# Splitting a scaled operand in two halves: the low half on GpSimd from a copy in SBUF, in place of VectorE from PSUM

## What was changed

`low` moves from VectorE's loop to GpSimd's, at the head of each even step, ahead of the step's `apply`; in the second projection it moves to the tile with n % 6 = 5. The scaled copy goes to an SBUF tile `ys` with two slots instead of a PSUM bank, and ScalarE now waits for the low half two groups back. VectorE keeps `multiply` and `gather`. The last feed-forward tile's sum is written to `zl`, a slot of `x1`, instead of `zz`, and its statistics use slot 0.

```diff
+        ys = sb("ys", [P, 2, NA, QW])
+        zl = x1[:, 0]
...
-                    if u * NQ + q >= 1:
-                        act.wait_ge(yl_ready, u * NQ + q)
+                    if u * NQ + q >= 2:
+                        act.wait_ge(yl_ready, u * NQ + q - 1)
                     cols = slice(q * QW, (q + 1) * QW)
-                    nc.scalar.activation(b_y[:, :].rearrange("p (a w) -> p a w", w=QW), y[:, u % NG, :, cols], ACT.Copy,
+                    nc.scalar.activation(ys[:, q % 2], y[:, u % NG, :, cols], ACT.Copy,
                                          scale=scale(u)).then_inc(ys_ready, 1)
...
-                def low(u, q):
-                    dve.wait_ge(yh_ready, u * NQ + q + 1)
-                    cols = slice(q * QW, (q + 1) * QW)
-                    dve.wait_ge(ys_ready, u * NQ + q + 1)
-                    nc.vector.tensor_tensor(
-                        yl[u % 2][:, :, cols], b_y[:, :].rearrange("p (a w) -> p a w", w=QW),
-                        yh[u % 2][:, :, cols], ALU.subtract).then_inc(yl_ready, 1)
...
-                        if k % 2 == 0 and u + 1 < NU:
-                            low(u + 1, k // 2)
...
-                dve.wait_ge(oo_ready, k * NB + 1)
                 for h in range(2):
                     sum2_half(k, h)
                     dve.wait_ge(zz_ready, k * 2 + h + 2)
                     for b in (2 * h, 2 * h + 1):
-                        last = nc.vector.bn_stats(bst[:, 1, b, :], zz[:, b, :])
+                        last = nc.vector.bn_stats(bst[:, 0, b, :], zl[:, b, :])
...
             @block.gpsimd
             def _(pool):
+                def low(u, q):
+                    pool.wait_ge(yh_ready, u * NQ + q + 1)
+                    cols = slice(q * QW, (q + 1) * QW)
+                    pool.wait_ge(ys_ready, u * NQ + q + 1)
+                    nc.gpsimd.tensor_tensor(yl[u % 2][:, :, cols], ys[:, q % 2], yh[u % 2][:, :, cols],
+                                            ALU.subtract).then_inc(yl_ready, 1)
...
+                    if n >= NT and (n - NT) % 6 == 5 and 1 <= (n - NT) // 6 <= NQ:
+                        low(0, (n - NT) // 6 - 1)
                 for u in range(NU + 1):
                     for k in range(NA):
+                        if k % 2 == 0 and u + 1 < NU:
+                            low(u + 1, k // 2)
                         if k <= 1 and u >= 1:
                             apply(u - 1, NPAIR - 1 + k)
...
-                pool.wait_ge(oo_ready, (NA - 1) * NB + 1)
-                root(1, 2 * NA, slice(0, 2))
-                root(1, 2 * NA + 1, slice(2, 4))
+                root(0, 2 * NA, slice(0, 2))
+                root(0, 2 * NA + 1, slice(2, 4))
```

More of the change, by code:

```diff
@@ L739, in _ @@
                     act.wait_ge(rstd, 2 * NA + h)
-                    normalise(oo[:, 1], zz, 1, 2 * h, oo_ready)
+                    normalise(oo[:, 1], zl, 0, 2 * h, oo_ready)
                     if h == 0:
-                        normalise(oo[:, 1], zz, 1, 1, oo_ready)
+                        normalise(oo[:, 1], zl, 0, 1, oo_ready)
             @block.vector
@@ L860, in sum2_half @@
                     nc.vector.scalar_tensor_tensor(
-                        out=zz[:, 2 * h:2 * h + 2, :], in0=b_d[h][:, :].rearrange("p (b c) -> p b c", b=2),
+                        out=(zz if k < NA - 1 else zl)[:, 2 * h:2 * h + 2, :], in0=b_d[h][:, :].rearrange("p (b c) -> p b c", b=2),
                         scalar=QS / HS, in1=x1n[:, k % 3, 2 * h:2 * h + 2, :], op0=ALU.mult,
@@ L909, in _ @@
                         factors(1)
-                    if n % 6 == 2 and 1 <= n // 6 <= NQ:
-                        low(0, n // 6 - 1)
                 dve.wait_ge(x_lo, 2 * NT)
@@ L955, in _ @@
                     for b in (2 * h, 2 * h + 1):
-                        last = nc.vector.bn_stats(bst[:, 1, b, :], zz[:, b, :])
+                        last = nc.vector.bn_stats(bst[:, 0, b, :], zl[:, b, :])
                     last.then_inc(stats, 1)
                     dve.wait_ge(stats, 2 * NA + h)
-                    if h == 0:
-                        dve.wait_ge(rstd, 2 * NA - 1)
                     nc.vector.memset(tick[:, 0:1], 0.0)
                     for b in (2 * h, 2 * h + 1):
-                        last = nc.vector.bn_aggr(mv[:, 1, b, :], bst[:, 1, b, :])
+                        last = nc.vector.bn_aggr(mv[:, 0, b, :], bst[:, 0, b, :])
                     last.then_inc(mean_ready, 1)
@@ L966, in _ @@
                 dve.wait_ge(out_done[1], (NA // 2 - 1) * 16)
-                nc.vector.tensor_scalar(oo[:, 1, NB - 1, :], zz[:, NB - 1, :], rs[:, 1, NB - 1:NB], nb[:, 1, NB - 1:NB],
+                nc.vector.tensor_scalar(oo[:, 1, NB - 1, :], zl[:, NB - 1, :], rs[:, 0, NB - 1:NB], nb[:, 0, NB - 1:NB],
                                         ALU.mult, ALU.add).then_inc(oo_last, 1)
```

## What the kernel has to compute

```python
xp = (einsum('btd,de->bte', X, Wp) + bp).reshape(B, T, 4, D)
f  = (pos @ Wf + bf).reshape(T, 3, D)
y  = xp[:, :, 0, :]
for i in range(3):
    conv = irfft(rfft(y, n=2T) * rfft(f[:, i], n=2T))[:T]   # causal convolution along T
    y = conv * xp[:, :, i + 1, :]
x = layernorm(X + y)
h = silu(x @ wg.T) * (x @ wu.T)
out = layernorm(x + h @ wd.T)
```

## Baseline

| | |
|---|---|
| median of 3 runs | 840.88 us (840.73 to 841.27) |
| the profiled execution: its time, its span | 839.26 us, 837.5 us |
| projections and first splits | 0 to about 206 us |
| one unit, from 329.85 us to 360.04 us | 30.19 us |
| busy in it: TensorE, VectorE, ScalarE, GpSimd | 25.44, 20.63, 21.07, 10.35 us |
| granted TensorE clock in it, busy share of DMA | 1.00, 0.76 |
| feed-forward tiles | from about 565 us |

### Profiler output for the unedited kernel

One profiled execution on the slowest core, in us unless ns is written; L12 is line 12 of the kernel. 1 busy time (PEld: TensorE's weight loads), 2 busy tenths in 40 slices (PEclk: granted clock), 3 DMA queues, 4 the chain that ended last, 5 costly groups with the idle time before them and its releaser, 6 DMA issues.

```text
span 837.5 us, 16270 instructions
## 1 busy us (share of the span) xinstructions
PE 756.7 (90%) x6068; PEld 556.2 (66%) x6068; DVE 549.3 (66%) x1092; ACT 497.3 (59%) x976; POOL 419.1 (50%) x483
## 2 busy tenths in 40 slices
PE   6999989998888888888888888888999999999994
PEld 5888878886666666666666666664556656655663
DVE  5787767777666666766666666765656665666544
ACT  4355544443676666767766555435777577667743
POOL 3455535442333333333423333569787777787543
PEclk9999999999999999999999999999999999999997
DMA  8669759998877678777877979501113111310101
GB/s 292 207 202 311 241 202 303 317 322 300 241 217 212 182 221 228 200 200 206 226 211 203 276 205 292 165 27 51 51 51 96 57 51 54 98 51 26 51 28 50
DMA packets 161997, 144.97 MB, mean 173 GB/s; under 512 B 4096, under 2 KB 145408, under 8 KB 161664
## 3 DMA queue, kind: packets, MB, share of 16 engines
q1 hardware_dynamic: 160064, 138.50, 54.5%
q10 hardware_dynamic: 1856, 5.44, 2.0%
HBM read 109.58 MB, written 34.34 MB: 172 GB/s over the span
## 4 chain that ended last, share of the span: by engine, by line
PE 81%; issue 8%; DVE 7%; POOL 2%; ACT 1%; DMA 0%; POOLq 0%; DVEq 0%; ACTq 0%
PE bank L373 21%; PE bank L445 18%; PE bank L427 14%; PE bank L466 9%; PE bank L386 7%; PE bank L407 4%; DVE yl L823 4%; PE bank L409 3%; PE bank L408 3%; DVE prod L790 2%; PE bank L437 1%; POOL x L232 1%; PE bank L504 1%; DVE bst L829 0%; DMA xt<-in_XT 0%
## 5 line engine op out<-in xcount | busy, mean ns | idle before, releaser
L980 POOL TENSOR_TENSOR y<-y,gate 128x512 f32<-128x512 f32 (+1 forms) x108 | 124.1, 1154 | 232.9 <-DVE y L814 221.3
L373 PE MATMUL bank<-wps,xs 128*128 128x512 f32 x768 | 182.0, 396 | 9.0 <-DVE wps L748 6.8
L790 DVE TENSOR_TENSOR prod<-bank,wfx 128x512 f32<-128x512 f32 x180 | 124.4, 691 | 100.1 <-PE bank L386 99.2
L427 PE MATMUL bank<-prod,ei 128*128 128x256 f32 x720 | 186.1, 381 | 0.0
L373 PEld LDWEIGHTS bank<-wps,xs 128*128 128x128 f32 x768 | 144.1, 189 | 41.0 <-POOL xs L1007 10.3
L445 PE MATMUL bank<-xh,wq 128*128 128x512 f16 x384 | 145.6, 379 | 2.0 <-DVE hf L855 1.6
L445 PE MATMUL bank<-xl,wq 128*128 128x512 f16 x384 | 145.5, 379 | 0.0
L1007 POOL TENSOR_TENSOR xs<-xt,xs 128x256 fp32r<-128x256 f32 x128 | 92.8, 741 | 104.6 <-ACT xs L577 104.5
L999 POOL TENSOR_TENSOR hl<-hf,hh 128x512 f16<-128x512 f32 x95 | 109.2, 1158 | 54.1 <-ACT hh L634 53.9
L407 PE MATMUL bank<-yh,toep 128*128 128x64 f16 x768 | 88.3, 193 | 49.0 <-issue 26.7
L427 PEld LDWEIGHTS bank<-prod,ei 128*128 128x128 f32 x720 | 122.8, 190 | 11.5
(11 more groups left out here) (76 smaller groups left out, 1259.5 us busy)
## 6 DMA issues: line engine op xcount, KB each, us to landing
toep<-filter_rows SPq DMA_DIRECT2D x43, 1024.0 KB, 6.8
gate<-gates SPq DMA_DIRECT2D x48, 512.0 KB, 3.6
xt<-in_XT SPq DMA_DIRECT2D x31, 512.0 KB, 5.4
gates<-st SPq DMA_DIRECT2D x24, 512.0 KB, 4.1
gates<-toep SPq DMA_DIRECT2D x24, 512.0 KB, 4.2
xr<-in_X SPq DMA_DIRECT2D x16, 512.0 KB, 4.9
out_x<-oo SPq DMA_DIRECT2D x15, 512.0 KB, 3.2
toep<-filter_rows SPq DMA_DIRECT2D x10, 512.0 KB, 7.2
```

What stands on the lines that cost most here:

```text
L373: mm = pe.matmul(b_proj[n % PBK][:, :], xs[:, n % XSS, hx, k, :], wps[:, hw, k, p * 512:(p + 1) * 512], start=(k == 0 and q == 0), stop=(k ...
L427: mm = pe.matmul(b_out[m % 2][:, half * W:(half + 1) * W], ei[:, h, e0 * P:(e0 + 1) * P], prod[:, n % 3, h, :], start=(h == 0), stop=(h == 1))
L790: nc.vector.tensor_tensor(prod[:, n % 3].rearrange("p r (c b) -> p r c b", b=NB), b_state[:, 0:W].rearrange("p (c b) -> p c b", b=NB).unsq ...
L980: nc.gpsimd.tensor_tensor(y[:, u % NG, a:a + count, :], y[:, u % NG, a:a + count, :], gate[:, a:a + count, :], ALU.mult).then_inc(gated, 1)
```

## A guess before measuring

The prediction took the GpSimd loop (3.22 us a pair) and TensorE's work (3.18) as bounds and chose 3.30. From 840.9 us it took 42 for eleven units and 3 for the tail, adding 2 for filter loads: 798, range 788 to 818.

## Timing with the edit

The kernel now needs 6.5% less time.

The kernel after takes 786.86 us (median of 4 runs, 784.78 to 788.53), the kernel before 841.08 us (840.73 to 841.42): ratio 0.9354, 95% interval 0.9329 to 0.9379, so 54.2 us or 6.5% less. The profiled execution has a span of 783.0 us, against 837.5.

What follows compares the result with a forecast made beforehand.

Steps and rivals of the forecast that it cites:

- Moving it to GpSimd takes 0.68 us off the path: Before each Toeplitz group: the low half, queued behind VectorE's product, runs 339.66 to 340.34 us; moving it removes that time.
- The loop through GpSimd: Per step pair: gather, gate multiplication, subtraction and handing over total 4.05 us, so the period can't fall below 3.22 us.
- the 0.83 us of the prediction: TensorE wants the low half one period plus 0.83 us, the readout, after the start of an even product.
- TensorE's own work: Per step pair in the eleven units: TensorE's 25.4 us busy per unit, over 8, asks for 3.18 us.
- a gap of about 0.5: Before each Toeplitz group in the eleven units: one gap of about 0.5 us holds TensorE's missing time.
- I take 3.30: Period chosen for a step pair, above bounds of 3.22 and 3.18 us; a unit falls to 26.4 us.
- the 2 us kept back for filter loads: Whole kernel: 2 us added back to 796 us for filter loads, giving 798 us.
- about 0.87, which I take as enough: In the eleven units: DMA rises from 0.76 busy to about 0.87, taken as enough.
- keep their time: Projections: bound by TensorE, so their time stays the same.
- The tail, 3 us: Kernel's end: last sum starts near 825.7 instead of 829.45 us, but ScalarE is busy to 829.4; about 3 us gained.
- The way to slower: Strided subtraction on GpSimd takes 2.0 us, not 1.2: period 4.02, unit 32.2, kernel 860 us; slower overall had chance 0.05.

## Review

### Why the prediction missed, and what made the kernel faster

The prediction was 798 us with a range of 788 to 818; the kernel takes 786.86, just under it. The direction was right, and so was the mechanism, that the low half was late because it queued behind the product; the saving was sized too small.

**The main cause of the measured outcome** is the place, in an engine's program order, of the subtraction that makes the low half. Before, it stood on VectorE behind the even step's product, and that product had to wait for state matmuls that the subtraction doesn't need; it ended at 340.34 us, and TensorE, done with its readout at 339.89, got its next weights at 340.42. Such a wait came in every step pair. With only those two statements exchanged, in the kernel before, on the same engine and from the same PSUM bank, the kernel took 784.28 us instead of 840.52 (ratio 0.9324), a unit 24.76 us instead of 30.19. This is 56.2 us, more than the 54.2 of the whole change, and nothing had moved to GpSimd. By the Trainium skill (PSUM — Partial Sum Buffer, "Engine vs sequencer instructions"), the queues of ScalarE, VectorE and GpSimd are strictly first in, first out. The trace agrees: the subtraction began at 339.66, as the product of 339.06 to 339.75 ended, though the high half that it reads was ready at 337.93, by this row of the kernel before:

```profile
337.22 0.71 ACT L600 ACTIVATE yh<-y,scl 128x512 f16<-128x512 f32 x1
```

**"Moving it to GpSimd takes 0.68 us off the path":** the gap goes, but not because the engine is another one. VectorE did not have too much to do: with the subtraction ahead of the product and the copy in SBUF it was busy 22.9 of 24.9 us, and the kernel took 783.91 us. On GpSimd the subtraction again stands behind something, the gate multiplication. With the subtraction put ahead of the gate multiplication, still on GpSimd, the even products came every 3.10 us in place of 3.16 on average. In the first unit of the kernel after, TensorE stood idle for 2.19 us from 210.00, for a low half whose high half was ready at 207.05 but which ran on GpSimd only from 210.95 to 212.10, right behind a gate multiplication that began at 210.26. So the place on GpSimd is the worse of the two. A unit takes 25.23 us against 24.76 with the two statements exchanged on VectorE. That exchange together with the new tail was not run; 840.5 - 56.2 - 2.95 gives an estimate of 781.3 us, about 5.5 less than the kernel after.

**The copy and its depth** were not priced in the prediction, and they bring nothing: with one slot instead of two the kernel took 786.85 us; with the copy in SBUF alone, and the subtraction left behind the product, it took 848.42 against 840.93 us, slower by 0.87%.

**The loop through GpSimd, 4.05 us from one even product to the Toeplitz weights:** it measured 3.88 (312.46 to 316.34). The parts were 0.61 to the gather, 0.82 from there to the gate multiplication, 1.23 to the subtraction, 1.17 for it and 0.05 to hand over: the hand-overs had been put too high, since GpSimd starts its next instruction 0.05 us before the end of the last. The first weight load stood 0.78 us after the next even product (315.56), and that was already late: the step took 1.68 us, where steps without a wait take 1.55. With the load 0.67 us behind its product (319.46 and 318.79) the step took 1.59. So TensorE wants the half somewhat earlier than the 0.83 us of the prediction, the loop is shorter than its 4.05, and the two errors nearly cancel: the pairs settled at 3.16 us on average, not 3.22. The loop does hold the period, as the prediction had it.

**TensorE's own work, 3.18 us per pair:** it is 3.10, the distance of the even products where nothing holds TensorE up. The 25.44 us busy in a unit had held the restarts behind the pauses; with the same matmuls it was busy 24.63 us in the kernel after and 24.33 with the two statements exchanged. The chain of the kernel before:

```profile
339.02 0.86 PE bank L427 x4
339.88 0.56 issue
340.45 0.19 PE bank L407
...
341.30 0.86 PE bank L427 x4
```

and that of the kernel after, at the same place in its loop:

```profile
318.75 0.87 PE bank L429 x4
319.62 0.06 PE bank L409
...
320.34 0.86 PE bank L429 x4
```

A matmul of 128x64 in a running row adds 0.03 us to this chain; the first one after a pause adds 0.19, its whole length. From readout to readout the even step took 2.28 us before (339.02 to 341.30) and 1.59 after in this pair, 0.69 us less, where the prediction saw a gap of about 0.5. Over several pairs, even products stood 3.81 us apart before (301.26 to 316.49) and 3.16 after, 0.65 less. Eight times that is 5.2 us; a unit gained 4.96 of it, because in its first pair TensorE waits for the product in both kernels, and that pair went only from 3.79 to 3.39 us.

**"I take 3.30" is the step that failed.** Its two bounds for a pair of steps, 3.22 us for the loop through GpSimd and 3.18 for TensorE's own work, were each too high, and 0.08 us was added without a row behind it. Measured were 25.23 / 8 = 3.15 us. A unit put at 26.4 us gave a saving of 42 us in all; outside the tail it was 54.2 - 2.95 = 51.3. These 9.3 us, and the 2 us kept back for filter loads, are the whole miss of 11 us. At 4.96 us a unit, eleven units would have given 54.6: the first gave less, for its idle 2.19 us and whatever differs from one execution to the next, and so did the last two of the ten between the marks.

**DMA, "about 0.87, which I take as enough":** it was 0.86 to 0.95 in the first seven of the ten units between the marks, and that was enough: they took 25.23 to 25.30 us, and no filter load is in the chain there, though one took 7.7 us to land instead of 6.8. In the last three it was 1.01, 1.00 and 0.95, and they took 25.26, 25.50 and 25.73 us. In the last, where the weights of the feed-forward part come in as well, the chain runs through an 11.03 us filter load. So there is a cost, under 1 us in all, where 2 us had been kept back.

**The projections "keep their time":** they did nearly; one of their last runs of 36 matmuls, 8.34 us long, starts at 177.88 us before and at 178.17 after. The first readout follows at 206.82 and 206.04 us, so about 1 us was gained at their end. The first mark comes 3.1 us earlier, most of it by the first unit's shorter step pairs.

**The tail, 3 us:** 2.95 us were measured with that part alone. The reason given was half right: the buffer did hold the sum back, but ScalarE had no part in what followed. The prediction let the sum start near 825.7 and cut the gain for ScalarE's work up to 829.4. With its own place the sum started at 827.82, right behind TensorE's last product (827.80). In that execution the marks stand 1.3 us later than in the trace before (last mark 534.59 and 533.28), so this is 826.5 on the scale before, 2.94 us ahead of 829.45. TensorE, not the buffer or ScalarE, then sets the start of the sum. That the gain came out at 3 us as forecast is in part luck.

**The way to slower**, a subtraction of 2.0 us on GpSimd, did not come: it took 1.16.

### What to carry to other kernels

When an engine waits for a small operation on another, first ask what stands ahead of that operation in its engine's order and whether the operation needs it; exchanging two statements gave here what a new buffer and another engine had been built for. A bound for a loop is taken from the steps between busy instructions as well: a pause costs its own length and the restart behind it (0.16 us here), so busy time read next to pauses overstates the work. Before work is moved to another engine, read what it will stand behind there: here it was the gate multiplication, and a unit came out 0.5 us longer than by the exchange. Two bounds that lie close together are no reason to add a margin that no row shows.

### What the runs showed of the hardware

A subtraction on VectorE with both inputs in SBUF was held up by a GpSimd instruction that was already running. In the three cases read it ended 0.54 to 0.56 us after that one's end: GpSimd's ended at 312.67, 315.84 and 329.99, the subtraction at 313.23, 316.39 and 330.53, and took 1.04 to 1.36 us in place of 0.68. The gate multiplication kept its 1.28 us. With one input in PSUM the same overlap cost nothing: 0.68 us, 320.07 to 320.75, begun during a gate multiplication from 319.23 to 320.51. The 0.68 us by which the subtraction grew at a unit's turn (1.36 us in place of 0.68) equals what a unit lost with the copy in SBUF alone, 30.87 us in place of 30.19. The Trainium skill (SBUF — State Buffer, "Who interferes with whom") says that a VectorE instruction with two SBUF inputs contends with a GpSimd instruction that reads SBUF, that the shared port pair is an exclusive lock, and that issue order decides who blocks. These runs agree: the GpSimd instruction had begun first in all three cases, and the VectorE instruction was the one that took longer.

The four runs of the kernel after lie 3.75 us apart, those of the kernel before 0.69. That the fuller DMA queues do this was not tested.
